# An output projection in two rounded-fp32 passes, and patches of images 2 and 3 ahead of the expert weights, in an eight-core vision tower

## The chip, the cores and the metric

The kernel runs on the 8 cores of one Trainium2 chip. Each core works on 8 of the 64 images with its own copy of the weights; the cores exchange nothing. The time of a run is that of its slowest core, in microseconds (us). Each core has five engines that run side by side, each with its own queue of instructions, in order: PE (TensorE, matmuls), ACT (ScalarE), DVE (VectorE), POOL (GpSimd) and SP (SyncE, which here only issues transfers). They wait for one another by semaphores.

## The reference, cut to what matters

Per image, 196 patches of 768 numbers become 197 tokens of 192 channels; a class row makes 198 rows. Then come a float attention with softmax, a fixed-point attention, and a layer of eight experts of which each row takes two:

```python
tokens = jnp.einsum('npi,di->npd', patches, W_map) + b_map       # 196 x 768 by 768 x 192
x = (tokens - mean) / jnp.sqrt(var + LN_EPS) * ln_w + ln_b       # over the whole image
att = softmax(q @ k / 4);  h = tokens + att @ v                  # 12 heads of 16
x = qfix(layernorm(h), 32, 16)                                   # fixed point, qfix rounds and clips
q, k, v = qfix(x @ qfix(w) + qfix(b), 16, 8)
z = qfix(qfix(q @ k, 16, 8) @ v, 16, 8)                          # 16-bit integers over 256
h = h + qfix(z @ qfix(wp, 16, 8) + qfix(bp, 16, 8), 32, 8)       # the output projection
h = h + sum over the two best experts of gate * (layernorm(h) @ expert_w + expert_b)
```

## The kernel before, in words

A core holds an image as 2 tiles of 99 rows by 192 channels. Its work is a table of some hundred named steps for each image (`step_table`), stage by stage: `load` (rounded parts of the patches), `embed`, `soft` (float attention), `qkv` and `fixed` (fixed-point attention), `route` and `experts`. `setup` steps prepare the weights once. A planner (`Plan`) simulates the queues with a cost for each step, a distance between images (`STAGGER`) and an offset for each stage (`BACK`), and so writes the order of every engine's queue, which of two engines does a step that can be done by either, and which PSUM bank it takes. There are six such tiles: two G (general), two S (scores) and two T (transposed). Steps of several images are mixed in the order, so that PE has matmuls of one image while another image is on DVE or ACT.

Numbers that PE must multiply exactly are split into a high part (rounded to `float32r`) and a low part (what is left), and multiplied in passes of the rounded kind: the tokens in three passes (`three_passes`, lines 800 to 802), the fixed products and the experts in five matmuls (lines 840 to 844). The output projection (`project`, line 997) instead multiplies plain fp32, 6 matmuls an image (3 head groups by 2 tiles), which the trace shows as 12 records. What it multiplies, `zB`, is made from PSUM by ACT (`fixed.z`, to the 16-bit `z16`) and one DVE cast (`fixed.zf`, line 1377). The heads in z lie in slots of 32 rows, of which 16 hold data and 16 are zero; `vB`, the values that z is made from, has its second 16 columns of each head cleared once.

Start-up. SP issues in this order: map weights, patches of image 0, five small tables, patches of image 1, the float attention's weights `w_a` (97 rows), then seven transfers that share the semaphore `rest_loaded` (`w_b`, `b_b`, `w_p`, `b_p`, and the router's `w_r`, `b_r` and class row). Then it waits for all of these, issues the expert weights (1.5 MB) and their biases, and only then the patches of images 2 to 7, each when its buffer (two of them) is free. PE first runs 24 matmuls on ones to keep streaming, then tokens of image 0, tokens of image 1, then `setup.pwa` (lines 899 and 900), which places `w_a`; image 0's `embed.pxT` (line 788 with `xp`) follows. DVE quantises the weights of `rest` in place in three passes (lines 1209, 1211, 1212); ACT and DVE make the parts of the patches (`load.high`, line 528; `load.low`, line 531), POOL some of the low parts.

The tail: after the last projection PE has only expert pairs left (five matmuls each), and DVE adds each pair with its gates (line 1500).

## Time and profile before

| | us |
|---|---|
| three runs: median (lowest to highest) | 388.93 (386.44 to 389.32) |
| the profiled execution | 387.06 |
| its slowest core's span, first to last instruction | 385.3 |
| spans of the 8 cores | 376.7 to 385.3 |

Each digit of the next rows is the busy share of one fortieth of the span (9.6 us) in tenths; PEclk is the TensorE clock that the chip granted, in tenths of full.

```profile
PE   7580578897999999999999999999999989999896
DVE  3441799468458996999999899989989796999885
ACT  0110657725536987786986786685775563360000
POOL 8621453013212203224012021110013020000000
PEclk9575585677569999999999999999999996999999
DMA  6609302002000200000000000000000000000001
```

The first third is a ramp, with an idle stretch in slices 4 and 5 and a clock that goes up and down; then PE is full until the end.

### The profile page before, as it was taken

To read this page: it belongs to the slowest core of one execution; us is meant where nothing else is said; L and a number is where in the kernel's file an instruction comes from. 1 tells how busy PE (TensorE), PEld (TensorE's weight loads), DVE (VectorE), ACT (ScalarE), POOL (GpSimd) and SP (SyncE) were. 2 spreads that over 40 slices of the span, in tenths; PEclk is the share of its full clock that TensorE was granted. 3 is DMA by queue.
4 is the path that set the end of the run, shared out by engine and by line. 5 is a ranking of instruction groups with operands and counts; after the bars stand their busy time and mean duration, and the time that the engine had idled before them with its cause. 6 is when DMAs were issued, how large, how long until landed. Compare 5 with 4: busy or idle time off the path is not lost. (4 is left out here: it accounts for less than half of the span.)

```text
span 385.3 us, 9045 instructions; the slowest of 8 cores (376.7 to 385.3 us)
## 1 busy us (share of the span) xinstructions
PE 343.1 (89%) x3138; PEld 264.0 (69%) x3138; DVE 308.1 (80%) x948; ACT 208.9 (54%) x376; POOL 76.6 (20%) x113
## 2 busy tenths in 40 slices
PE   7580578897999999999999999999999989999896
PEld 6580467566668778678678777777776766767663
DVE  3441799468458996999999899989989796999885
ACT  0110657725536987786986786685775563360000
POOL 8621453013212203224012021110013020000000
PEclk9575585677569999999999999999999996999999
DMA  6609302002000200000000000000000000000001
GB/s 180 193 17 283 89 3 63 3 2 63 2 0 3 64 3 1 3 2 1 3 2 3 2 2 3 0 17 3 2 17 4 0 18 0 2 18 8 9 16 32
DMA packets 10139, 10.91 MB, mean 28 GB/s; under 512 B 640, under 2 KB 9421, under 8 KB 9968
## 3 DMA queue, kind: packets, MB, share of 16 engines
q1 hardware_dynamic: 10096, 10.35, 9.5%
q8 instruction: 26, 0.43, 0.5%
q14 instruction: 17, 0.14, 0.1%
HBM read 9.13 MB, written 1.22 MB: 27 GB/s over the span
## 5 line engine op out<-in xcount | busy, mean ns | idle before, releaser
L1500 DVE SCALAR_TENSOR_TENSOR acc<-G,gate,acc 99x192 f32<-99x192 f32 x112 | 46.4, 415 | 6.1 <-PE G L844 3.1
L1284 DVE TENSOR_REDUCE nm<-S 99x4 f32<-99x788 f32 x48 | 45.3, 970 | 2.3 <-PE S L923 2.2
L1058 ACT ACTIVATE S<-S 99x800 int16<-99x800 f32 x48 | 39.9, 835 | 10.3 <-PE S L957 10.2
L1100 ACT ACTIVATE PA<-S 99x792 f32<-99x792 f32 x48 | 38.4, 830 | 9.1 <-PE S L946 8.8
L1271 DVE SCALAR_TENSOR_TENSOR stA<-hiA,Wa,S 128x396 fp32r<-128x396 f32 x48 | 29.5, 616 | 9.9 <-ACT hiA L1058 8.6
L800 PE MATMUL G<-W_map_high,XT_high 128*99 128x192 f32 x96 | 26.9, 281 | 6.5 <-POOL xTC_low L1583 5.8
L864 PE MATMUL S<-xTA,Wa 64*128 64x198 f32 x192 | 28.1, 424 | 0.4 <-ACT xTA L528 0.3
L840 PE MATMUL G<-We_high,xTC_high 128*99 128x384 f32 x64 | 25.7, 401 | 2.5 <-DVE acc L1500 1.5
L528 ACT ACTIVATE XT_high<-XT 128x594 fp32r<-128x594 f32 x14 | 9.2, 693 | 34.0 <-PE G L802 18.1
L528 DVE CAST SB<-S 99x800 f32<-99x800 int16 x44 | 26.1, 597 | 0.9 <-PE G L968 0.7
L802 PE MATMUL G<-W_map_high,XT_low 128*99 128x192 f32 x96 | 26.4, 275 | 0.0
L801 PE MATMUL G<-W_map_low,XT_high 128*99 128x192 f32 x96 | 26.3, 274 | 0.0
L1058 ACT ACTIVATE hiA<-S 128x792 fp32r<-128x792 f32 x24 | 19.9, 830 | 11.4 <-PE S L864 11.4
L968 PE MATMUL G<-PA,vA 99*32 99x198 f32 x384 | 25.4, 385 | 0.4 <-DVE zA L528 0.4
L946 PE MATMUL S<-stA 64*99 64x198 f32 x192 | 20.5, 306 | 5.1 <-DVE nm L1284 3.2
L528 ACT ACTIVATE stA<-T 2x396 fp32r<-2x396 f32 x38 | 18.6, 493 | 10.7 <-PE T L788 9.0
L864 PEld LDWEIGHTS S<-xTA,Wa 64*128 64x128 f32 x192 | 19.7, 231 | 5.4 <-issue 4.3
L800 PEld LDWEIGHTS G<-W_map_high,XT_high 128*99 128x99 f32 x96 | 18.1, 189 | 7.3 <-issue 5.9
L968 PE MATMUL G<-SB,vB 99*32 99x200 f32 x384 | 22.5, 347 | 0.1
L1560 POOL TENSOR_TENSOR rstdC<-varC,halfneg 99x2 f32<-99x2 f32 x8 | 6.6, 820 | 77.5 <-DVE varC L1338 77.5
L923 PE MATMUL S<-stA 64*99 64x198 f32 x192 | 19.3, 301 | 3.0 <-DVE stA L1271 2.5
L844 PE MATMUL G<-We_low,xTC_low 97*99 97x384 f32 x64 | 21.8, 341 | 0.0
(199 smaller groups left out, 888.5 us busy)
## 6 DMA issues: line engine op xcount, KB each, us to landing
XT<-x_dram SPq DMA_DIRECT2D x8, 588.0 KB, 6.0
SB<-w_e_dram SPq DMA_DIRECT2D x1, 1536.0 KB
out_dram<-acc SPq DMA_DIRECT2D x8, 148.5 KB
PA<-wmap_dram SPq DMA_DIRECT2D x1, 576.0 KB, 5.6
PA<-w_b_dram SPq DMA_DIRECT2D x1, 576.0 KB
Wp<-w_p_dram SPq DMA_DIRECT2D x1, 288.0 KB
hiA<-w_a_dram SPq DMA_DIRECT2D x1, 218.2 KB
addend<-pos_dram SPq DMA_DIRECT2D x1, 148.5 KB
```

The source lines that it names most:

```text
L528: return nc.scalar.activation(dst, src, ACT.Copy) if self.key == "ACT" else nc.vector.tensor_copy(dst, src)
L800: mm(dst, x_high[:, c, rows], w_high[:, c, columns], start=(c == 0), stop=False)
L801: mm(dst, x_high[:, c, rows], w_low[:, c, columns], start=False, stop=False)
L802: last = mm(dst, x_low[:, c, rows], w_high[:, c, columns], start=False, stop=(c == chunks - 1))
L840: mm(dst, x_high[:, 0, rows], w_high[:, 0, columns], start=True, stop=False)
L864: last = mm(b[:, pair, s * ROWS:(s + 1) * ROWS], Wqk[rows, g, s, :], xTA[rows, g, :], start=True, stop=True)
L968: last = mm(b[32 * j:32 * j + 32, 0:n], v[:, t, 4 * g + j, :], weights[0:T, pair, j % 2, t, :], start=(t == 0), stop=(t == 1))
L1058: return nc.scalar.activation(dst, src, ACT.Copy, scale=scale)
L1100: nc.scalar.activation(PA[0:T, (PAIRS * i + p) % D_PARTS].rearrange("p h c r -> p h (c r)"), bank(f"soft.psc{p}", i)[0:T, :, 0:2 * ROWS], ...
L1271: v.scalar_tensor_tensor(stA[:, g, s], hiA[:, (GROUPS * i + g) % D_HIGH, :, columns], low_rows[:, s:s + 1], bank(f"soft.pqk{g}", i)[:, :, ...
L1284: v.tensor_reduce(nm[:, (GROUPS * i + g) % 2, pair], scores[:, :, :, 1:], AX.X, ALU.max, negate=True)\
L1500: v.scalar_tensor_tensor(acc[:, d, t, :], bank(f"experts.pe{u}", i)[0:T, e * W:(e + 1) * W], gate[:, i % D_XTC, t, 2 * q + e:2 * q + e + 1 ...
```

## The change

It does these things.

- **Projection.** The weights are kept as `Wp_high` and `Wp_low`, and PE multiplies each in the rounded kind: 12 matmuls an image instead of 6 of plain fp32. z needs a high and a low part too; they lie side by side in the rows. `vB` now holds each head's 16 values twice (in all 32 columns), so that z comes out twice; a new step `fixed.zh` rounds `z16` to `zhB` (on DVE or ACT), and `fixed.zf` subtracts `zhB` from `z16` in the second half of each slot only, by a per-row factor of 0 or -1 (`low_rows[:, 2:3]`). The weight rows are loaded twice to match, in 8 pieces of 16 rows.
- **Setup.** Two new steps make `Wp_high` (planned on ACT) and `Wp_low` (on DVE). The raw `Wp` lies in the buffer `hiA`, so ACT's second `soft.hi` of image 0 waits for `Wp_low`. `vB` is no longer cleared. One reduce is added on DVE.
- **Transfers.** `rest` loses the router's three small ones, which follow image 2's patches with a semaphore of their own; the expert weights follow image 3's patches. SP no longer waits for `rest`.
- **Order.** PE starts with 60 matmuls on ones instead of 24. The planner's costs, `STAGGER` and `BACK` are others, so every queue has another order.

```diff
-        add(f"fixed.zf{g}", "DVE", 270, f"fixed.z{g} fixed.pout-1")
-    add("fixed.pout", "PE", 2000, "fixed.zf0 fixed.zf1 fixed.zf2 setup.bp2", "G", "fixed.o32")
+        either(f"fixed.zh{g}", {"DVE": 260, "ACT": 340}, f"fixed.z{g} " + (f"fixed.zf{g - 1}" if g else f"fixed.zf{GROUPS - 1}-1"))
+        add(f"fixed.zf{g}", "DVE", 350, f"fixed.zh{g} fixed.pout-1")
+    add("fixed.pout", "PE", 1100, "fixed.zf0 fixed.zf1 fixed.zf2 setup.wp_low", "G", "fixed.o32")
...
-    STAGGER, WINDOW = 12612.0, 50.0
+    STAGGER, WINDOW = 15278.0, 50.0
...
-        FIRST_CONSTS, ONES_MADE, FIRST_FILLERS = len(fills), len(zeros) + 2, 24
+        FIRST_CONSTS, ONES_MADE, FIRST_FILLERS = len(fills), len(zeros) + 2, 60
...
+            def weighted_high(self, i, g):
+                self.wait(f"fixed.z{g}", i)
+                if g or i:
+                    self.wait(f"fixed.zf{(g - 1) % GROUPS}", i if g else i - 1)
+                self.copy(zhB[:], z16[:, (GROUPS * i + g) % 2, :]).then_inc(engine_done[self.key]["fixed"], 1)
...
-            weights([(Wb, w_b), (bias_b, b_b), (Wp[:], w_p), (bp[:], b_p), (Wr[:], w_r), (br[:], b_r),
-                     (clsrow[:, 0, :], cls)], rest_loaded)
-            sp.wait_ge(rest_loaded, 16 * REST)
-            weights([(We, w_e), (bias_e[0], b_e[:, 0:bias_e[0].shape[1]]),
-                     (bias_e[1], b_e[:, bias_e[0].shape[1]:])], experts_loaded)
+            weights([(Wb, w_b), (bias_b, b_b), (bp[:], b_p),
+                     *((Wp[o:o + DH], w_p[o // 32 * 32:o // 32 * 32 + DH]) for o in range(0, 128, DH))], rest_loaded)
             for step, i in plan.order["SP"]:
                 if step == "experts.out":
                     result(i)
                 elif i > 1:
                     patches(i)
+                if step == "load.x" and i == 2:
+                    weights([(Wr[:], w_r), (br[:], b_r), (clsrow[:, 0, :], cls)], router_loaded)
+                if step == "load.x" and i == 3:
+                    weights([(We, w_e), (bias_e[0], b_e[:, 0:bias_e[0].shape[1]]),
+                             (bias_e[1], b_e[:, bias_e[0].shape[1]:])], experts_loaded)
...
-                        last = mm(b[0:T, t * W:(t + 1) * W], zB[:, g, t * TP:t * TP + T], Wp[:, g, :],
-                                  start=(g == 0), stop=(g == GROUPS - 1))
+                        dst, z = b[0:T, t * W:(t + 1) * W], zB[:, g, t * TP:t * TP + T]
+                        mm(dst, z, Wp_high[:, g, :], start=(g == 0), stop=False)
+                        last = mm(dst, z, Wp_low[:, g, :], start=False, stop=(g == GROUPS - 1))
...
-                copy(vB[i % D_V][:, :, :, 0:DH], v16[:].rearrange("p t (h e) -> p t h e", h=HEADS))\
-                    .then_inc(act_done["qkv"], 1)
+                twice = v16[:].rearrange("p t (h e) -> p (t h) e", h=HEADS).unsqueeze(2).to_broadcast([T, 2 * HEADS, 2, DH])
+                copy(vB[i % D_V][:].rearrange("p t h (n e) -> p (t h) n e", n=2), twice).then_inc(act_done["qkv"], 1)
...
-                v.tensor_copy(zB[:, g, :], z16[:, (GROUPS * i + g) % 2, :]).then_inc(dve_done["fixed"], 1)
+                v.scalar_tensor_tensor(zB[:, g, :], zhB[:], low_rows[:, 2:3], z16[:, (GROUPS * i + g) % 2, :],
+                                       ALU.mult, ALU.add).then_inc(dve_done["fixed"], 1)
```

The order of SP's queue at start-up, from `w_a` on, first before and then of the change. `XT` is the buffer of the patches (here image 2, then 3), `SB` receives the expert weights.

```order
L761 DMA hiA<-w_a_dram 97x576
L761 DMA PA<-w_b_dram 128x1152
L761 DMA PA<-b_b_dram 33x576
L761 DMA Wp<-w_p_dram 128x576
L761 DMA bp<-b_p_dram 99x192
L761 DMA Wr<-w_r_dram 128x16
L761 DMA br<-b_r_dram 99x8
L761 DMA clsrow<-cls_dram 1x192
L761 DMA SB<-w_e_dram 128x3072 [waits rest_loaded]
...
L751 DMA XT<-x_dram 128x6x196 [waits act_load_done,dve_load_done]
L751 DMA XT<-x_dram 128x6x196 [waits dve_load_done,act_load_done]
```

```order
L782 DMA hiA<-w_a_dram 97x576
L782 DMA PA<-w_b_dram 128x1152
L782 DMA PA<-b_b_dram 33x576
L782 DMA bp<-b_p_dram 99x192
L782 DMA hiA<-w_p_dram 16x576 x8
L772 DMA XT<-x_dram 128x6x196 [waits act_load_done,dve_load_done]
L782 DMA Wr<-w_r_dram 128x16
L782 DMA br<-b_r_dram 99x8
L782 DMA clsrow<-cls_dram 1x192
L772 DMA XT<-x_dram 128x6x196 [waits dve_load_done,act_load_done]
L782 DMA SB<-w_e_dram 128x3072
```

Image 2's patches moved from behind the expert weights to right behind `rest`, and the wait for `rest` is gone from SP.

The start of PE's queue, before and of the change. The matmuls of `W_map` are tokens of image 0 (first stretch) and image 1 (second); those on `hiA` are `setup.pwa`; `xp` is image 0's normed rows.

```order
L1031 MATMUL G<-ones 99x99 x23
L800 MATMUL G<-W_map_high,XT_high 99x192 [waits dve_load_done,dve_setup_done,addends_loaded,consts_made]
...
L848 MATMUL G<-rowsum,ones 99x1 [waits dve_embed_done]
...
L854 MATMUL G<-sqs,ones_not 99x1 [waits dve_embed_done,act_embed_done]
L855 MATMUL G<-sqs,ones 99x1
L899 MATMUL T<-hiA 64x64 [waits pool_setup_done,floats_loaded]
L900 MATMUL T<-hiA 64x32
...
L788 MATMUL G<-ident,xp 128x99 [waits dve_embed_done]
```

```order
L1055 MATMUL G<-ones 99x99 x59
L823 MATMUL G<-W_map_high,XT_high 99x192 [waits dve_load_done,dve_setup_done,addends_loaded,consts_made]
...
L922 MATMUL T<-hiA 64x64 [waits pool_setup_done,floats_loaded]
L923 MATMUL T<-hiA 64x32
...
L871 MATMUL G<-rowsum,ones 99x1 [waits dve_embed_done]
...
L877 MATMUL G<-sqs,ones_not 99x1 [waits dve_embed_done,act_embed_done]
L878 MATMUL G<-sqs,ones 99x1
...
L811 MATMUL G<-ident,xp 128x99 [waits dve_embed_done]
```

`setup.pwa`, with its wait for `w_a` (`floats_loaded`), moved from behind image 1's tokens to ahead of them.

DVE's queue around a projection's input (of image 1), before and of the change.

```order
L1301 TENSOR_TENSOR nms<-nm,nms 99x8 [waits dve_soft_done]
L1453 TENSOR_TENSOR sel<-eq,total 99x16 [waits dve_route_done]
L1377 CAST zB<-z 128x200 [waits pe_fixed_done,act_fixed_done]
L1455 SCALAR_TENSOR_TENSOR rest<-sel,pr 99x16 [waits dve_route_done]
L528 CAST SB<-S 99x800 [waits pe_fixed_done,act_fixed_done]
```

```order
L1327 CAST nms<-nm 99x8 [waits pe_soft_done,dve_soft_done]
L533 CAST zhB<-z 128x200 [waits dve_fixed_done,act_fixed_done]
L1330 TENSOR_TENSOR nms<-nm,nms 99x8 [waits dve_soft_done]
L1454 TENSOR_TENSOR sc<-G,br 99x16 [waits pe_route_done,router_loaded]
L1313 TENSOR_REDUCE nm<-S 99x4 [waits dve_soft_done,pe_soft_done]
L1406 SCALAR_TENSOR_TENSOR zB<-zhB,Wa,z 128x200 [waits pe_fixed_done,dve_fixed_done]
```

One cast became a cast and an operation on two inputs. Over the 8 images DVE has 17 of the casts to `zhB` and ACT 7, DVE has 37 instead of 44 of the 99x800 casts to `SB`, and ACT 11 instead of 4.

## Rows read from the trace of the kernel before

**Rows 1.** All cores: span and mean granted clock; core 1 is the slowest.

```profile
core 1: 385.3 us, clock 0.894
core 5: 376.7 us, clock 0.913
```

**Rows 2.** The page: busy us, share of the span, instructions.

```profile
PE 343.1 (89%) x3138; PEld 264.0 (69%) x3138; DVE 308.1 (80%) x948; ACT 208.9 (54%) x376; POOL 76.6 (20%) x113
```

**Rows 3.** Windows of core 1: length, busy us by engine, clock, DMA share, GB/s.

```profile
120.00:300.00 180.00, 175.85 (x1902) 133.44 (x1900) 165.61 (x553) 134.96 (x242) 35.01 (x42) 1.00 0.03 7
...
91.80:112.30 20.50, 19.31 (x125) 12.97 (x126) 10.72 (x31) 10.51 (x18) 3.00 (x4) 0.50 0.11 30
```

**Rows 4.** Who waited for whom: us in total, times, longest.

```profile
ACT XT_high L528 <- DMA XT<-x_dram: 15.9, 1, 15.9
...
PE G L788 <- DVE xp L1257: 12.4, 1, 12.4
```

**Rows 5.** Timeline of SP's issues: start us, us taken, transfer.

```profile
6.58 1.09 SPq L761 DMA_DIRECT2D hiA<-w_a_dram  x1
...
13.93 0.41 SPq L761 DMA_DIRECT2D Wp<-w_p_dram  x1
...
26.72 0.35 SPq L761 DMA_DIRECT2D SB<-w_e_dram  x1
...
28.20 97.44 SPq L751 DMA_DIRECT2D XT<-x_dram  x6
```

**Rows 6.** Windows of core 1 at start-up, same columns as rows 3.

```profile
18.95:26.65 7.70, 6.47 (x48) 6.17 (x47) 2.38 (x6) 1.69 (x5) 2.29 (x2) 0.72 0.06 22
29.30:39.30 10.00, 0.30 (x2) 0.25 (x2) 0.80 (x4) 0.36 (x1) 1.02 (x1) 0.55 0.99 290
```

**Rows 7.** Timeline of PE at start-up: start us, us, instruction, idle before.

```profile
1.46 6.82 PE L1031 MATMUL G<-ones 99*99 99x99 f32 x48 [1.46 <-POOL ones L1580]
...
14.05 0.45 PE L800 MATMUL G<-W_map_high,XT_high 128*99 128x192 f32 x1 [5.77 <-POOL xTC_low L1583]
...
20.14 0.34 PE L1031 MATMUL G<-ones 99*99 99x99 f32 x2
...
22.83 0.30 PE L800 MATMUL G<-W_map_high,XT_high 128*99 128x192 f32 x1 [0.75 <-DVE XT_low L531]
...
28.05 0.34 PE L899 MATMUL T<-hiA 97*64 97x64 f32 x4
...
42.25 1.33 PE L788 MATMUL G<-ident,xp 99*128 99x99 f32 x6 [12.43 <-DVE xp L1257]
```

**Rows 8.** Timeline of DVE and POOL at start-up.

```profile
29.36 0.75 DVE L1212 TENSOR_SCALAR PA<-PA 128x1152 f32<-128x1152 f32 x1
29.51 1.02 POOL L1539 TENSOR_TENSOR rstdA<-varA,halfneg 99x1 f32<-99x1 f32 x1 [4.95 <-DVE varA L1246]
...
40.37 1.82 DVE L1257 SCALAR_TENSOR_TENSOR xp<-xn,rstdA,lnb 99x384 f32<-99x384 f32 x1
...
49.71 3.45 POOL L531 TENSOR_TENSOR We_low<-SB,We_high 128x1536 fp32r<-128x1536 f32 x1 [1.27 <-ACT We_high L528]
50.25 3.33 DVE L1257 SCALAR_TENSOR_TENSOR xp<-xn,rstdA,lnb 99x384 f32<-99x384 f32 x1
```

**Rows 9.** Timeline of PE: a token pass at full clock, and one projection.

```profile
117.79 0.25 PE L801 MATMUL G<-W_map_low,XT_high 128*99 128x192 f32 x1
...
120.75 0.25 PE L801 MATMUL G<-W_map_low,XT_high 128*99 128x192 f32 x1
...
152.03 2.12 PE L997 MATMUL G<-Wp,zB 128*99 128x192 f32 x12
153.98 0.51 PE L788 MATMUL T<-ident,nms 99*98 99x99 f32 x4
```

**Rows 10.** Groups of DVE instructions: busy us, mean ns, idle before.

```profile
L1271 DVE SCALAR_TENSOR_TENSOR stA<-hiA,Wa,S 128x396 fp32r<-128x396 f32 x48 | 29.5, 616 | 9.9 <-ACT hiA L1058 8.6 <-PE G L968 1.1
L528 DVE CAST SB<-S 99x800 f32<-99x800 int16 x44 | 26.1, 597 | 0.9 <-PE G L968 0.7
L1377 DVE CAST zB<-z 128x200 f32<-128x200 int16 x24 | 6.1, 255 | 0.0
```

More of the change, by code:

```diff
@@ L133, in step_table @@
     either("qkv.mid2", {"DVE": 390, "ACT": 860}, "qkv.mid")
-    add("qkv.vB", "ACT", 530, f"qkv.v fixed.pz2-{D_V}")
+    add("qkv.vB", "ACT", 850, f"qkv.v fixed.pz2-{D_V}")
     for p in range(PAIRS):
@@ L176, in step_table @@
     for name, engine, ns, after in (
-            ("W_map", "DMA", 7000, ""), ("addends", "DMA", 4000, ""), ("rest", "DMA", 6000, "setup.addends"),
-            ("W_e", "DMA", 6000, "setup.rest"),
+            ("W_map", "DMA", 6000, ""), ("addends", "DMA", 3000, ""), ("rest", "DMA", 5000, "setup.Wa"),
+            ("W_e", "DMA", 9000, "load.x--3"),
             ("high_map", "DVE", 760, "setup.W_map"), ("low_map", "DVE", 1500, "setup.high_map"),
@@ L186, in step_table @@
         once.append((f"setup.{name}", {engine: ns}, None, None, after.split()))
+    once.append(("setup.wp_high", {"ACT": 660, "DVE": 460}, None, None, ["setup.wp2"]))
+    once.append(("setup.wp_low", {"POOL": 1700, "DVE": 460}, None, None, ["setup.wp_high"]))
     once.append(("setup.pwa", {"PE": 2000}, "T", "setup.wv", ["setup.place", "setup.Wa"]))
@@ L344, in tower @@
         We_high, We_low = (sb(f"We_{n}", [128, 2, NE * W], F32R) for n in ("high", "low"))
-        Wa = sb("Wa", [128, GROUPS * 5 * PART + 2])
-        Wp = sb("Wp", [128, GROUPS, W])
+        Wa = sb("Wa", [128, GROUPS * 5 * PART + 3])
+        Wp_high, Wp_low = (sb(f"Wp_{n}", [128, GROUPS, W], F32R) for n in ("high", "low"))
         bp = sb("bp", [T, W])
@@ L1074, in float_high_part @@
                     act.wait_ge(*done(f"soft.k{g + GROUPS - D_HIGH}", i - 1))
+                elif g == 1:
+                    act.wait_ge(*done("setup.wp_low"))
                 copy(hiA[:, (GROUPS * i + g) % D_HIGH], bank(f"soft.pqk{g}", i)[:, :, 0:2 * ROWS])\
```

43 lines of the change are left out of this document (27 added, 16 removed).

## The prediction

> **What bounds the kernel now.** I start with the spans of the cores: core 1 ends last, at 385.3 us [rows 1]; all views below are of it. The page gives PE 89% of the span and DVE 80% [rows 2], but an average says little here, so next come the windows. From 120 to 300 us PE is busy for 175.85 of 180 us at full clock and DVE for 165.61, ACT for 134.96 [rows 3]: PE bounds that stage with 4.2 us idle, and DVE follows with 14.4. The other idle time of PE lies in the ramp, and the waits name its largest piece: PE waited 12.4 us, once, for DVE's `xp` of image 0, and ACT 15.9 us, once, for a transfer of patches [rows 4]. The timelines show them to be one event. PE has nothing from 29.8 to 42.25 [rows 7]. POOL had the reciprocal deviation ready at 30.5, but DVE, done with weights at 30.1, did `xp` only at 40.37 [rows 8]. In its queue, `load.low` of image 2 stood ahead, that needed ACT's rounding, and ACT waited for image 2's patches. Those were issued at 28.20, behind 1.5 MB of expert weights, which SP held back until 26.72 for `rest` [rows 5].
>
> **The patches of images 2 and 3.** The change issues image 2 right behind `rest`. In place of `w_p` (issued at 13.93, 0.41 us [rows 5]) come `bp` and eight pieces; by the 0.41 of that issue at least and the 1.09 of `w_a` at most, SP reaches image 2 between 17.6 and 23.7 us. The DMA engines moved 290 GB/s at a share of 0.99 when full, but from 18.95 to 26.65 us only 22 GB/s at a share of 0.06, one sixteenth [rows 6]: one of 16 engines was still working off a queue of its own. Image 2 has a sixteenth of its 588 KB there as well, 37 KB or 1.7 us at 22 GB/s, so it lands about 28.4 instead of 38.9 us. ACT can use it only when tokens of image 1 have freed the buffer, later than that (below). This wait is gone.
>
> **Late next: `w_a`.** PE now has `setup.pwa` ahead of image 1's tokens, so PE waits for `w_a`. In the kernel before it came so late in PE's queue (28.05 [rows 7]) that no wait shows its landing. Bounds: issue ended at 7.7, and all of `rest`, queued behind it, was there at 26.65. If the one slow engine carries all of `w_a`, its 218 KB take 9.9 us at 22 GB/s; a sixteenth of the 1.0 MB of `rest` behind it takes 2.9 us; so it lands near 23.5. I take that, the row being an exact sixteenth.
>
> The Trainium skill (DMA: Bandwidth & Descriptors, section "Why a DMA increments its semaphore by 16 and not by 1") says that the number of engines of a transfer is the largest up to 16 that divides its outermost dimension, which for 97 rows is one. The share of 0.06 agrees. A `w_a` spread over all 16 would be there by 15 us, and the start-up gain below would be some 3 us larger.
>
> **Start-up, worked out.** 60 matmuls on ones end at 1.46 + 60 x 0.284 = 18.5 at the latest (24 took 6.82 [rows 7]); tokens of image 0 take 3.3 to 6.1 us (14.05 to 20.14 at half clock [rows 7]; 36 x 0.09 at full [rows 9]) and end between 17.4 and 24.6. Before about 23.5 PE has nothing to follow them with, so neither the late end nor a higher clock from the 36 extra matmuls changes much. From 23.5: `pwa` 1.8 (all that PE did from 28.05 to its stop at 29.8 took 1.75 [rows 7]), tokens of image 1 5.5 (they lay between 22.83 and 28.05 before [rows 7]), to 30.8; squares and variance 0.8 (before, POOL began 1.5 after 28.05 [rows 8]); POOL 1.0; `xp` 0.6 to 1.8 (0.616 for a like operation [rows 10], 1.82 here [rows 8]). PE takes up `xp` at 34.2 instead of 42.25: **-8**. Not all of it is safe: the weight passes that DVE did while PE and DVE were short of work (3.2 us) now partly follow `xp`, and `Wp_low` and a reduce are new (0.8); against that, three of the parts of `Wb` went from DVE to ACT and POOL (1.5). I count these as even. Ends: -12 (the whole wait goes) and -3 (gap refilled by DVE's setup work and a later tokens pass). Expert weights: issued some 4 us after image 2 instead of 1.5 before, they land about 36 us; POOL worked on them at 49.71 [rows 8], behind ACT, so they are covered by 12 us.
>
> **The projection on PE.** Now: from 152.03 to the next start at 153.98, 1.95 us for 12 records [rows 9]. After: 12 rounded matmuls of the same 192 columns. The nearest row is the token pass of the same shape: 33 from 117.79 to 120.75, 0.090 each [rows 9], so 1.08. Saved 0.87 an image, **-7.0** for eight, all at places where PE is full.
>
> **The projection's inputs.** DVE: 24 casts of 0.255 go (-6.1); 17 casts to `zhB` come (+4.3); 24 two-input operations come, not in the trace in this shape; between the cast of the same shape, 0.255, and the two-input operation on 396 elements from PSUM, 0.616 [rows 10], I take 0.36, half of the elements of the latter plus a fixed part (+8.6; ends 6.1 and 14.8); 7 casts to `SB` fewer (7 x 0.597 = -4.2 [rows 10]). Net +2.6, other swaps about zero. ACT gets `vB` twice as wide, 7 `zhB` and 7 `SB`, some 11 us, less what moved to DVE; its slack from 120 to 300 us is 45 us [rows 3], which hides it unless the slack is not where it is needed. The longer chain (z, zh, zf, with one `zhB` for three groups) costs a queue slot, not PE time, as other images' matmuls stand between.
>
> What does PE's saving become? In the full stage PE falls by 4.4 and DVE rises by about 2; DVE's idle falls from 14.4 to about 8 in the shorter stage. Both then are 95% busy in queues fixed in order, and each waits for the other in turn. I take **-4** of the -7 (ends 0 and -7).
>
> **Sum**, against the profiled execution's 387.06 us (span 385.3 and 1.8 around it): 387.06 - 8 - 4 = 375. The median of the runs, 388.93, is 1.9 higher than this execution; I add half of that: **376 us**.
>
> **The rivals.**
> - *Both savings in full, and the clock with them.* From 91.8 to 112.3 us PE worked 19.3 us at half clock [rows 3]; at full it would need about half. Core 5 had a mean clock of 0.913 against 0.894 and a span 8.6 us shorter [rows 1]. With a shorter gap at start the ramp may be granted full clock earlier: 387 - 9 - 7 - 6 = 365 us. Against it: PE still idles some 6 us before `w_a`, and the ramp's gaps of image 0 and 1 stay. Chance 0.22.
> - *DVE takes over as the bound.* If the new operation costs 0.6, DVE gains 9 us and PE's saving is all lost: only start-up is left, 387 - 8 + 1 = 380 us. Chance 0.15.
> - *Start-up gives little* (DVE's setup work fills the gap): 387 - 3 - 2 = 382 to 386 us. Chance 0.08.
> - *POOL and DVE collide.* `xp`, which reads two SBUF inputs, took 3.33 us instead of about 0.6 while POOL was at its 3.45 us operation [rows 8]. `zB` was a one-input cast and is such an operation now, 24 times. POOL is busy for 35 of 180 us [rows 3], so some 5 of 24 meet it, at up to 2.7 us: 13 us at most, in the stage where DVE is nearly full: 387 - 8 + 7 = 386 us. The Trainium skill (GPSIMD Engine Reference, section "Key points") has the contention for DVE instructions with two SBUF inputs; the trace agrees. Chance 0.06.
> - *Slower: the clock stays at half for longer.* The new order may leave PE sparser in the ramp (image 1 and 2 spread by the larger distance), and 6 us of nothing before `w_a` starts it cold. PE loses up to 9.7 us for each 20.5 us at half clock [rows 3]. Half clock to 140 instead of 112 us costs 13 and eats the whole gain; this is the point from which it decides; to 155, 387 - 12 + 20 = 395 us. Chance 0.07.
> - The change not doing what it says has no room beside these: the order of SP's queue is plain.
>
> The forecast, 370 to 380 us, has the remaining 0.42.
>
> **Numbers.** About 1% is what a measurement of this kernel can tell from no change (385.0 to 392.8). Below 385: 0.42 + 0.22 + 0.15 + half of the next two, 0.07 = 0.86; I say 0.85 faster, 0.08 the same, 0.07 slower. The range takes in the first rival's 365 and the third's 385: 364 to 386, leaving some 0.06 below and 0.12 above.
>
> **What would show it.** Patches of image 2 land at 27 to 30 us, and no wait for them over 3 us. PE waits at `pwa` for `w_a` until 22 to 25 us. PE takes up `xp` at 32 to 37 us. A projection occupies PE for 1.0 to 1.2 us; the two-input operation takes 0.3 to 0.45 us. In the full stage PE idles more than 2.5% and DVE is over 93% busy. Wrong would be: full clock from another time than 90 to 115 us (by far the largest lever), `xp` after 38 us, or DVE waits that grow by more than 5 us in the full stage.

## The result and the profile after

The changed kernel was timed in turn with the kernel before on one chip: 389.8 us median against 386.5, ratio 1.0066 with a 95% interval of 1.0034 to 1.0097. It is slower by 0.7%, inside the 1% that the prediction called no change; 376 was forecast, in a range of 364 to 386. (In some executions the cores of one die run at a lower clock and take longer: the ratios leave these out, the medians beside them do not, and the profiles of runs 8, 9, 12, 13 and 15 below are of such executions, so they are read for places and single operations.)

The spans of the cores come first, as in [rows 1]. Before they lay between 376.7 and 385.3 us; now two cores are far below and the slowest is above.

```profile
core 2: 371.8 us, clock 0.936
core 3: 386.3 us, clock 0.890
```

Then core 3's page, busy us first, against [rows 2]: DVE rose by 9.5 us and PE by 7.1, where PE was to fall. The windows, columns as in [rows 3], tell why: from 120 to 300 us PE was granted a mean clock of 0.93 instead of 1.00, and it idles 7.2 us instead of 4.2.

```profile
PE 350.2 (91%) x3212; PEld 269.7 (70%) x3212; DVE 317.6 (82%) x961; ACT 212.3 (55%) x381; POOL 87.7 (23%) x120
...
PEclk9968855695599999975959999999999899999999
```

```profile
120.00:300.00 180.00, 172.81 (x1837) 129.40 (x1835) 162.56 (x529) 131.93 (x236) 39.17 (x47) 0.93 0.03 7
```

In the clock's row the 7, 5, 5 of slices 18, 19 and 21 are new; before, nothing lay between slice 12 and the 6 at slice 34.

**Start-up** went nearly as worked out. SP's issues (start, us taken) show image 2's patches at 17.88 instead of 28.20 [rows 5], ahead of the expert weights. PE's timeline (start, us, instruction, idle before and who ended it) shows the wait for `w_a` and the one for `xp`:

```profile
17.88 0.55 SPq L772 DMA_DIRECT2D XT<-x_dram  x1
...
22.98 1.93 SPq L782 DMA_DIRECT2D SB<-w_e_dram  x1
```

```profile
22.80 0.49 PE L922 MATMUL T<-hiA 97*64 97x64 f32 x4 [4.26 <-DMA hiA<-w_a_dram]
...
33.90 0.73 PE L811 MATMUL G<-ident,xp 99*128 99x99 f32 x6 [2.38 <-DVE xp L1286]
```

`xp` is taken up at 33.90 against 42.25 [rows 7]. But DVE's timeline right behind it is crowded with setup work, and one of its operations, beside two of POOL, took 2.99 us instead of 0.75 [rows 8, for the same shape]:

```profile
34.20 0.75 DVE L1240 TENSOR_SCALAR PA<-PA 128x1152 f32<-128x1152 f32 x1
...
35.87 2.99 DVE L1241 TENSOR_SCALAR PA<-PA 128x1152 f32<-128x1152 f32 x1
```

**A projection** now lasts 1.15 us, 147.10 to the next start at 148.25, against 1.95 [rows 9]. Its inputs (groups of DVE: busy us, mean ns, idle before) cost more than I took:

```profile
147.10 0.33 PE L1021 MATMUL G<-Wp_high,zB 128*99 128x192 f32 x1
...
148.25 0.51 PE L811 MATMUL T<-ident,nms 99*98 99x99 f32 x4
```

```profile
L1406 DVE SCALAR_TENSOR_TENSOR zB<-zhB,Wa,z 128x200 fp32r<-128x200 f32 x24 | 10.3, 430 | 0.1
...
L533 DVE CAST zhB<-z 128x200 fp32r<-128x200 int16 x17 | 4.7, 277 | 0.6 <-ACT z L1082 0.4
```

**Where the clock falls.** On every core PE stands still for 1.57 us at one place between 178 and 192 us, ahead of the third `soft.pz` of image 4. On core 2, the fastest, the timelines of PE, DVE and POOL show it:

```profile
180.19 0.90 PE L991 MATMUL G<-PA,vA 99*32 99x198 f32 x16 [1.57 <-DVE hm L1347]
```

```profile
176.52 1.40 DVE L1503 TENSOR_SCALAR den<-den 99x2 f32<-99x2 f32 x1
177.84 0.46 DVE L533 CAST XT_high<-XT 128x594 fp32r<-128x594 f32 x1
178.22 0.15 DVE L1505 RECIPROCAL den<-den 99x2 f32<-99x2 f32 x1
178.29 0.18 DVE L1340 RECIPROCAL rden<-G 99x8 f32<-99x8 f32 x1
178.41 1.44 DVE L1511 TENSOR_TENSOR gate<-sel,den 99x16 f32<-99x16 f32 x1
179.77 0.28 DVE L1347 TENSOR_TENSOR hm<-G,rden 99x128 f32<-99x128 f32 x1
```

```profile
176.46 1.44 POOL L536 TENSOR_TENSOR XT_low<-XT,XT_high 128x594 fp32r<-128x594 f32 x1
178.38 1.44 POOL L536 TENSOR_TENSOR XT_low<-XT,XT_high 128x594 fp32r<-128x594 f32 x1 [0.47 <-DVE XT_high L533]
```

Two operations of 2 and 16 numbers a row took 1.40 and 1.44 us; the first takes 0.17 us at its median over the eight images. Both end when POOL's operation ends (177.92 and 177.90, 179.85 and 179.82). `hm`, which frees the bank that PE waits for, stood behind them. The Trainium skill (SBUF — State Buffer, section "Who interferes with whom") calls the port pair that DVE and POOL share an exclusive lock: who issues first has it for the whole instruction, and the other is blocked. By that, a small operation of DVE ends just behind POOL's long one, and the trace agrees, with 0.02 and 0.03 us. Behind the stop the clock falls, on each core within 4 us of its start; on core 1 (PE's stop ends at 181.3):

```profile
175.00:180.00 5.00, 4.73 (x58) 3.61 (x56) 4.43 (x18) 3.61 (x6) 2.61 (x3) 1.00 0.02 5
...
185.00:190.00 5.00, 5.00 (x42) 3.58 (x42) 3.88 (x11) 3.70 (x8) 2.97 (x5) 0.50 0.00 0
190.00:195.00 5.00, 5.00 (x29) 3.48 (x29) 2.38 (x9) 2.37 (x4) 1.51 (x2) 0.50 0.01 3
```

I kept one table through all experiments, from PE's records and the clock's, means over the 8 cores in us: from the second token matmul to image 0's first soft `pz`; from there to the start of the last projection; from there to PE's end; and the time at half clock after 115 us, without the very end.

| kernel | start | middle | tail | half clock |
|---|---|---|---|---|
| before | 53.2 | 274.9 | 34.5 | 9 |
| after | 50.9 | 272.6 | 37.7 | 20 |

The mean core gained only 1 us of the 10 or more expected (image 0's tokens, too, begin 0.6 us later behind 60 matmuls on ones), and the slowest core lies 6.5 us over the mean of the spans instead of 4.9.

That one execution is no accident. Each run lists the spans of its eight cores, so the mean core (the mean of the eight spans) can be had for all executions that the ratios keep: 381.0 us before (80 executions) and 380.5 after (14), while the slowest core lies 3.3 us over the mean before and 7.2 after. So the mean core is as fast as before, and the whole loss is spread between the cores. The spread is the clock's: over the eight cores of the changed kernel the time at half clock in the whole span runs from 48 us (core 2) to 85 (core 3), and a line through the eight points rises by 0.40 us of span for each of them and misses none by more than 1.1 us. (In the ramp, before 115 us, the half clock had shrunk, from 61 to 47 us on the mean core.)

### The profile page after: what moved, and what is told of

Its sections match the earlier page's. It is cut to its first block and busy times, and to the rows that moved or that the text cites. A ratio compares the mean times of both kernels' runs of the same rounds, so it can differ in the third digit from the quotient of the medians.

```text
span 386.3 us, 9250 instructions; the slowest of 8 cores (371.8 to 386.3 us)
## 1 busy us (share of the span) xinstructions
PE 350.2 (91%) x3212; PEld 269.7 (70%) x3212; DVE 317.6 (82%) x961; ACT 212.3 (55%) x381; POOL 87.7 (23%) x120
## 5 line engine op out<-in xcount | busy, mean ns | idle before, releaser
L887 PE MATMUL S<-xTA,Wa 64*128 64x198 f32 x192 | 29.9, 448 | 0.2 <-DVE stA L1300 0.2
L863 PE MATMUL G<-We_high,xTC_high 128*99 128x384 f32 x64 | 25.3, 396 | 4.1 <-DVE sel L1499 1.1
L991 PE MATMUL G<-PA,vA 99*32 99x198 f32 x384 | 26.3, 395 | 2.1 <-DVE hm L1347 1.6
L824 PE MATMUL G<-W_map_low,XT_high 128*99 128x192 f32 x96 | 25.3, 263 | 0.0
L825 PE MATMUL G<-W_map_high,XT_low 128*99 128x192 f32 x96 | 25.2, 263 | 0.0
L969 PE MATMUL S<-stA 64*99 64x198 f32 x192 | 21.5, 316 | 4.0 <-DVE nm L1313 2.1
L887 PEld LDWEIGHTS S<-xTA,Wa 64*128 64x128 f32 x192 | 21.4, 248 | 5.0 <-issue 3.4
L533 DVE CAST SB<-S 99x800 f32<-99x800 int16 x37 | 23.5, 635 | 1.4 <-ACT S L1082 1.1
L946 PE MATMUL S<-stA 64*99 64x198 f32 x192 | 20.6, 306 | 3.9 <-DVE nm L1313 3.3
L969 PEld LDWEIGHTS S<-stA 64*99 64x99 f32 x192 | 13.7, 184 | 12.6 <-issue 7.0
L866 PE MATMUL G<-We_high,xTC_high 128*99 128x384 f32 x64 | 21.7, 340 | 0.0
L864 PE MATMUL G<-We_low,xTC_high 128*99 128x384 f32 x64 | 21.7, 339 | 0.0
```

The source lines that it names most:

```text
L863: mm(dst, x_high[:, 0, rows], w_high[:, 0, columns], start=True, stop=False)
L864: mm(dst, x_high[:, 0, rows], w_low[:, 0, columns], start=False, stop=False)
L866: mm(dst, x_high[:, 1, rows], w_high[:, 1, columns], start=False, stop=False)
L887: last = mm(b[:, pair, s * ROWS:(s + 1) * ROWS], Wqk[rows, g, s, :], xTA[rows, g, :], start=True, stop=True)
L969: last = mm(s[0:T, h, t * ROWS:(t + 1) * ROWS], stA[rows, g, 1, pair, tile_rows(t)], stA[rows, g, 0, pair, :], start=True, stop=True)
L991: last = mm(b[32 * j:32 * j + 32, 0:n], v[:, t, 4 * g + j, :], weights[0:T, pair, j % 2, t, :], start=(t == 0), stop=(t == 1))
```

## The experiments

The change has three parts that can be had apart: the transfers, the projection, and the order of the queues, which the planner made anew. In the first four runs the old or the new order was kept row for row, and new steps were put in ahead of their users; the new order brings its 60 first matmuls on ones, the old one its 24.

**1. Transfers alone.**

```diff
-            sp.wait_ge(rest_loaded, 16 * REST)
-            weights([(We, w_e), ...], experts_loaded)
...
+                if step == "load.x" and i == 3:
+                    weights([(We, w_e), ...], experts_loaded)
```

> The kernel before, with every engine's queue and the projection as they were; only SyncE's issues differ: the patches of images 2 and 3 ahead of the expert weights, and no wait for the biases and projection weights. Theory 1 (the new order of the queues opens a stall of PE near 180 us behind which the clock falls, and that eats the savings): this kernel has none of that order, so image 2's patches land near 28 us, PE takes up the first image's xp some 6 us sooner, no stretch at half clock appears between 112 and 300 us, and the time is 380 to 383 us. Theory 2 (the lighter projection itself lowers the clock): the same time, 380 to 383. Theory 3 (the start-up gain is lost later in the start-up, to set-up work on DVE and to DVE beside POOL): 385 to 387, with the first image's first weighted sum (soft.pz) of PE less than 2 us sooner than before.

378.8 us, ratio 0.979 (0.974 to 0.984): lower than any of the theories had it. (The router's small transfers moved as in the change, which the cut above leaves out; `w_p` stayed one piece.)

**2. Projection alone, old order.** The high part `zh` on DVE ahead of each `zf`, old transfers.

> The changed projection (two rounded passes, high and low parts of z side by side) in the order of the queues of the kernel before and with its transfers; the new steps are put in just ahead of the step that uses them. Theory 1 (order): the projection slot of PE falls from 1.95 to 1.1 us, eight times, no new stretch at half clock, 380 to 383 us. Theory 2 (the lighter projection itself lowers the clock): stretches of 10 us or more at half clock appear between 140 and 204 us as in the changed kernel, 386 to 390 us. Theory 4 (DVE's 24 added casts take it back): no new half clock, but PE's idle time behind DVE grows by some 5 us, 385 to 388 us.

394.0 us, ratio 1.020 (1.016 to 1.024). All three theories put it lower.

**3. Both, old order.**

> Projection and transfers as changed, but every queue in the order of the kernel before (the new steps put in just ahead of their users, the set-up product of the head weights behind image 1's tokens again, 24 matmuls on ones at the start). Theory 1 (order): the savings of both add up and nothing takes them back: 375 to 379 us, no half clock between 140 and 300 us. Theory 2: new half clock in 140 to 204 us, 383 to 388. Theory 3 (start-up gain lost): the time of the kernel with the projection alone, within 1 us.

386.3 us, ratio 1.001 (0.998 to 1.004). The savings do not add up, so theory 1 falls for this run, which has none of the new order.

**4. New order and transfers, old projection.**

> The changed kernel's order of the queues, its transfers and its 60 first matmuls on ones, with the projection of the kernel before (one plain fp32 matmul per group and image half, no zhB, no parts). Theory 1 (order): the stall near 180 us and the long half-clock stretches behind it are there as in the changed kernel, 390 to 396 us (the changed kernel plus the 7 us that its projection saves on PE). Theory 2 (the lighter projection lowers the clock): no half clock between 140 and 204 us, 380 to 384 us.

389.9 us, ratio 1.012 (1.006 to 1.018).

| time, us | old projection | new projection |
|---|---|---|
| old order, old transfers | 385.7 (before) | 394.0 |
| old order, new transfers | 378.8 | 386.3 |
| new order, new transfers | 389.9 | 389.8 (after, timed apart) |

The transfers are worth 7 to 8 us with either projection. The new projection costs 8 us in the old order, with either transfers, and nothing in the new one. The new order costs 11 us with the old projection and 2 to 3.5 with the new (by the ratios and by the medians). And the half clock near 190 us is in run 4 as well, on all eight cores and behind the same 1.57 us stop, so it comes with the order and not with the lighter matmuls (theory 2 falls).

| kernel | start | middle | tail | half clock |
|---|---|---|---|---|
| 1 | 45.0 | 274.7 | 34.1 | 8 |
| 3 | 45.3 | 283.6 | 34.7 | 17 |
| 4 | 49.9 | 276.6 | 38.4 | 16 |

Run 4 against run 1: of 11 us, 5 are lost at start-up, 2 in the middle and 4 in the tail, where 29 expert pairs instead of 27 are left behind the last projection. My theory 1 had the stop as the main cost of the order; it is the smallest of the three. Run 3 against run 1: the loss is all in the middle, 9 us, though its projections last 1.2 us instead of 1.95.

**5. to 7. What of the projection costs.** In the old order with new transfers: the high part on ScalarE, written into `zB` itself (5); the old projection with each cast made twice on DVE (6); the new matmuls with no high part at all (7; it leaves out the split of z, so its output is another, and PE does the same matmuls).

```diff
-                self.copy(zhB[:], z16[:, (GROUPS * i + g) % 2, :])
+                self.copy(zB[:, g, :], z16[:, (GROUPS * i + g) % 2, :])   # 5, in ACT's queue
+                v.tensor_copy(zhB[:, g, :], z16[...])                     # 6, ahead of the cast to zB
-                v.scalar_tensor_tensor(zB[:, g, :], zhB[:], low_rows[:, 2:3], z16[...], ALU.mult, ALU.add)
+                v.tensor_copy(zB[:, g, :], z16[...])                      # 7
```

> As the run with both parts of the change in the old order of the queues (386.3 us), but each group's high part of z is made by ScalarE right behind its copy of z (written into zB itself, where the low part's operation then works in place), so that DVE's queue has 24 operations of 257 ns less. Theory A (DVE has no room: every added us of DVE between 150 and 330 us stops PE): 379 to 381 us, PE's idle time back near that of the run with the transfers alone. Theory B (what costs is the longer chain z, high part, low part, projection, which is as long here): 385 to 388 us. Theory C (the two rounded passes themselves cost PE time elsewhere): 385 to 388 us.

> The run with the transfers alone (378.8 us) plus nothing but 24 more casts on DVE, each the same cast of z as the one behind it (255 ns), into a tile that nobody reads. The projection is the old one. Theory A (DVE's added work is the cost): 384 to 388 us, with new half-clock stretches behind PE's waits for DVE. Theory B (chain): the cast lies in the same chain, so 382 to 386. Theory C (the rounded passes): 379 to 380 us.

> As the run with both parts in the old order (386.3 us), but no high part is made and zB is a plain cast of z (255 ns, the old operation), so the low half of the rows holds z again and the output differs; PE does the same 96 rounded matmuls. It leaves DVE's queue as long as before the change. Theory A (DVE's added work is the cost): 371 to 374 us, the transfers' gain plus the 6 us that the projection's slots lose on PE. Theory C (the rounded passes cost elsewhere): 383 to 387. If PE's saving is worth nothing because DVE sets the pace anyway: 378 to 380.

377.3 (ratio 0.978), 376.5 (0.977) and 377.1 us (0.978). Run 5 takes the whole 9 us back, as theory A said; run 6 contradicts it, since 6 us more on DVE cost nothing. And run 7 shows that the saving on PE, with DVE as light as before, is worth under 2 us in the time.

On the mean core it is another matter: there run 7 is 5.4 us under run 1 (367.4 against 372.8), most of the 6.4 that the lighter slots save. The time does not show it, because in each of these executions one core stays behind, at 374.6 to 376.0 us, where the next has at most 371.4. In the profiled one the fastest and the slowest read:

```profile
core 4: 364.6 us, clock 0.939
core 6: 375.4 us, clock 0.895
```

So PE's saving is real, and what keeps it from the time is a core that runs longer at half clock: core 6 has 17 us of it after 115 us, core 4 none.

**11, 12, 15, 16. Sum or chain?** All in the order of run 3. Run 11 is run 7 with 24 casts that nobody needs (it and run 15 leave out the split of z too). Run 12 is run 3 with `zh` written in place. Run 16 is run 12 with the next step of DVE moved between `zh` and `zf`. Run 15 is run 7 with 24 longer operations that nobody needs.

```diff
+                v.scalar_tensor_tensor(zhB[:], spent[:, 0:320], low_rows[:, 2:3], spent[:, 320:640], ALU.mult, ALU.add)  # 15
                 v.tensor_copy(zB[:, g, :], z16[...])
```

> As the run with the new projection matmuls and no high part (377.1 us): zB is a plain cast, the low half of the rows holds z again, so the output differs. Added: 24 casts of 255 ns on DVE, each just ahead of the cast to zB, into zhB, with the same wait for the previous group as the high part has; nothing waits for them alone. DVE's added work is 6.1 us, as in the run with each cast twice and the old projection (376.5). Theory A2 (DVE's added work counts as soon as PE's slots are short): 382 to 386 us. Theory B (it is the chain: low part waits for high part, which waits for z, on the same engine): 376 to 379 us.

> As the run with both parts in the old order of the queues (386.3 us): the high part stays on DVE just ahead of the low part, but goes into zB itself, and the low part works in place, so that the high part waits for the last projection instead of for the previous group's low part. It differs from the run with the high part on ScalarE (377.3) only in the engine. If the single buffer zhB was the cost: 378 to 381 us. If DVE's added time was (theory A2) or the wait of one DVE step for the one right ahead of it: 384 to 388 us.

> As the run with the new projection matmuls and a plain cast to zB (377.1 us; the low half of the rows holds z again, so the output differs). Added: 24 operations on DVE of two inputs from a weight tile, 320 elements, some 0.55 us each, ahead of each cast, into a tile that nobody reads: DVE has the added time of the high part, the low part and the wait between them (13 us), but no step waits for another of these. Theory A3 (the sum of DVE's added time, free up to some 6 us and dear beyond): 384 to 388 us. Theory B (the wait of one step for the one right ahead of it): 376 to 379 us.

> As the run with the high part made in zB on DVE (386.0 us), with one step of DVE moved between the high part and the low part of each group (the step that stood behind the low part), so that the low part no longer waits for the step right ahead of it. DVE's work is the same. Theory B: 378 to 382 us. Theory A3: 384 to 388 us.

In the groups of DVE (columns as above) the added operations of runs 3 and 15 read:

```profile
L1589 DVE SCALAR_TENSOR_TENSOR zB<-zhB,Wa,z 128x200 fp32r<-128x200 f32 x24 | 10.2, 426 | 1.0 <-DVE zhB L716 0.2
...
L716 DVE CAST zhB<-z 128x200 fp32r<-128x200 int16 x24 | 6.2, 257 | 0.1
```

```profile
L1591 DVE SCALAR_TENSOR_TENSOR zhB<-W_map_high,Wa 128x320 bf16<-128x320 f32 x24 | 13.1, 548 | 0.3
```

And the timeline of run 3 shows a second cost: an operation usually starts 0.08 us before the one ahead of it ends; `zB`, which waits for `zhB`, starts 0.03 us behind its end. That is 0.11 us, 24 times.

```profile
158.78 0.26 DVE L716 CAST zhB<-z 128x200 fp32r<-128x200 int16 x1
159.07 0.43 DVE L1589 SCALAR_TENSOR_TENSOR zB<-zhB,Wa,z 128x200 fp32r<-128x200 f32 x1
159.41 0.17 DVE L1668 SCALAR_TENSOR_TENSOR rest<-sel,pr 99x16 f32<-99x16 f32 x1
```

| run | added to DVE over 24 plain casts, us | time, us | ratio to before | mean core, us |
|---|---|---|---|---|
| 1 (old matmuls) | 0 | 378.8 | 0.979 | 372.8 |
| 6 (old matmuls) | 6.1 | 376.5 | 0.977 | 372.5 |
| 7 | 0 | 377.1 | 0.978 | 367.4 |
| 5 | 4.0 | 377.3 | 0.978 | 371.2 |
| 11 | 6.2 | 375.9 | 0.974 | 370.3 |
| 16 | 10.3 | 382.7 | 0.992 | 376.9 |
| 3, 12 | 10.3 and 2.6 of waits | 386.3, 386.0 | 1.001, 0.998 | 380.7, 379.3 |
| 15 | 13.1 | 385.9 | 1.000 | 380.9 |

Run 15 has no chain and costs as much as run 3, so theory B falls and so does the single `zhB` (run 12). It is the sum. In the time up to 6 us are free, the next 4 cost some 6, the next 3 again some 3. (Run 16 could be read as the chain; with run 15 it is the 2.6 us of waits that it saves.) The mean core says it with less of a step: with the old matmuls 6 us are free, but with the new ones 4 to 6 us already cost 3 to 4, and 13 cost 13. DVE has room only as long as PE has not been relieved.

**8. to 10. What of the order costs.** The changed kernel with `setup.pwa` behind image 1's tokens (8); with POOL's low parts of image 7 later (9); with the planner's old numbers (10).

```diff
+        plan.order["PE"].remove(("setup.pwa", 0))                              # 8
+        plan.order["PE"].insert(plan.order["PE"].index(("embed.ptok", 1)) + 1, ("setup.pwa", 0))
+        pool[at:at] = [("load.low0", 7), ("load.low1", 7)]                     # 9: behind soft.H0 of image 4
-    STAGGER, WINDOW = 15278.0, 50.0                                            # 10, and BACK likewise
+    STAGGER, WINDOW = 12612.0, 50.0
```

> The changed kernel with one step moved: PE's set-up product of the head weights (which waits for w_a) stands behind image 1's tokens instead of ahead of them. If that wait is what delays the first image's xp (34.6 us on the mean of the cores against 32.3 in the run with the transfers alone), image 1's tokens start near 22.5 instead of 25.5 us, xp near 32.5, and the time is 387 to 389 us; if DVE's and ScalarE's set-up work holds xp and the first q, k products anyway, tokens start sooner but pqk0 stays at 38 to 39 us and the time stays at 389 to 390.

> The changed kernel with two steps of POOL moved: the low parts of image 7's patches (1.44 us each), which ran at 176.5 to 179.8 us on core 2 beside DVE's two small gate operations (99x2 and 99x16, 1.40 and 1.44 us there instead of 0.16) and ahead of the hm step that PE's stop of 1.57 us waited for, come behind soft.H0 of image 4 (some 6 us later). If that meeting of POOL and DVE makes the stop, and the stop brings the half clock behind it (3 to 20 us on every core), the stop is gone, the half clock between 176 and 205 us gets shorter by 10 us on most cores, and the time is 384 to 387 us. If the half clock has another cause, the stop goes but the time stays at 388 to 390.

> The changed kernel (its steps, costs, transfers, 60 first matmuls), with only the planner's eight distances and its stagger set back to the numbers of the kernel before, so that the planner makes an order of its own from them. Theory O (the numbers, which let the images start farther apart and hold the experts back, cost at start-up and in the tail what they save in the middle): pqk0 starts near 35 us, 27 pairs of experts are left behind the last projection, and the time is 380 to 385 us. If the steps themselves cost (as in the run with both parts in the old order, 386.3): 385 to 390 us.

Run 8: 388.7 us, ratio 1.008; on the mean of the cores `xp` is taken up 3.1 us sooner (31.5 against 34.6) and image 0's first soft `pz` comes 2.7 us sooner, and the time is the same. The wait for `w_a` is real, and what it gives back at start-up does not reach the slowest core. Run 9: 388.3 us (too few executions were left for a ratio); the 1.57 us stop was gone, and another of 2.58 us had come behind another operation of POOL (at 186.6 us on core 4, where the first had been at 180.2). Here it is on core 0:

```profile
188.25 0.64 PE L868 MATMUL G<-Wb_high,xTB_high 128*99 128x384 f32 x1 [2.58 <-POOL xTB_low L541]
```

On all eight cores 7 to 10 us at half clock now begin at this stop, within 2 us of its end. The clock moved with the stop, which speaks for the stop as its cause, but the time could not show it. Run 10: 389.0 us, ratio 1.005: theory O falls. The old numbers bring the old tail back (33.3 us), with a start of 49.4 and a middle of 282.4 like run 3's: for a DVE this full the planner finds no order that is short in all three.

**13, 14, 17, 18. Is it the stops that bring the clock down?** Matmuls on ones were put into them, written to a bank of T that is free.

```diff
+                if (step, i) in MORE:
+                    spare = vacant(*next step that fills a T bank)[0:T, 0:T]
+                    for _ in range(MORE[step, i]):
+                        mm(spare, ones[:], ones[:], start=True, stop=True)
```

> As the run with both parts in the old order of the queues (386.3 us), with 5 matmuls on ones in each of three stops of PE: ahead of the turned xp of images 5 and 6 and ahead of the fifth soft scores of image 5 (0.93, 0.87 and 0.83 us on core 4). The stretches of half clock of 7 to 11 us that begin at 205 to 210 us on all cores follow the last two. If the stops bring them: they are gone or 3 us long, and the time is 381 to 384 us. If not: they stay, 386 to 388 us.

Run 14 is run 3 with three stops filled: 381.8 us, ratio 0.988 (0.983 to 0.993), 4.5 us less. On core 4 run 3 reads as follows, first the timeline, then the windows:

```profile
202.15 0.53 PE L994 MATMUL G<-ident,xp 99*128 99x99 f32 x4 [0.87 <-DVE o L1596]
203.51 0.61 PE L1152 MATMUL S<-stA 64*99 64x198 f32 x8 [0.83 <-issue]
204.60 1.57 PE L1174 MATMUL G<-PA,vA 99*32 99x198 f32 x16 [0.48 <-DVE zA L716]
```

```profile
205.00:210.00 5.00, 5.00 (x46) 3.06 (x38) 2.08 (x8) 1.86 (x3) 0.61 (x1) 0.50 0.01 3
210.00:215.00 5.00, 5.00 (x36) 3.69 (x33) 3.59 (x9) 3.41 (x6) 0.58 (x1) 0.51 0.00 0
```

and run 14 at the same place of the program:

```profile
198.28 1.12 PE L1266 MATMUL T<-ones 99*99 99x99 f32 x10
199.23 0.51 PE L994 MATMUL G<-ident,xp 99*128 99x99 f32 x4
199.58 1.04 PE L1266 MATMUL T<-ones 99*99 99x99 f32 x10
200.58 0.62 PE L1152 MATMUL S<-stA 64*99 64x198 f32 x8
201.67 0.90 PE L1174 MATMUL G<-PA,vA 99*32 99x198 f32 x16 [0.47 <-DVE zA L716]
```

```profile
202.00:207.00 5.00, 4.86 (x71) 3.52 (x63) 3.83 (x14) 3.98 (x8) 0.67 (x1) 1.00 0.00 0
207.00:212.00 5.00, 4.91 (x47) 3.88 (x45) 5.00 (x13) 3.98 (x8) 2.03 (x3) 1.00 0.02 3
```

The half clock at 205 to 220 us, on all eight cores of run 3, is on none of run 14. DVE's work was the same, so of the 8 us that run 3 loses against run 1, some half came back with the filled stops. A stop does not bring half clock each time: run 14's cores still stand for 1.18 us at 301 to 308 us, and two of the eight have half clock behind it; behind a stop of 0.8 us at some 150 us, in both runs, none has any.

> The changed kernel with 9 matmuls on ones (99 columns, some 0.17 us each at full clock) put ahead of the third soft.pz of image 4, into a bank of T that is free, so that PE works through its 1.57 us stop there instead of standing still. Nothing else waits for them. If the stop brings the half clock behind it: no or shorter half clock between 180 and 205 us on most cores, 385 to 388 us. If the half clock has another cause (the lighter work of the stretch): the same half clock, 389 to 391 us.

388.5 us, ratio 1.010 (1.004 to 1.016, from two executions): no gain. The profile fits that: the half clock behind the filled stop was gone on seven cores, yet three cores had 14 us of it from 168 us on, as core 3 of the changed kernel has, and these were the slowest. One stop filled is not enough where the slowest core counts.

> Both parts of the change in the old order of the queues with the high part on ScalarE (377.3 us), and matmuls on ones in six stops of PE (4 ahead of a turned z of image 3, 4 and 3 ahead of the turned xp of images 5 and 7, 5 ahead of the fifth soft scores of image 5, 3 ahead of the fixed q, k products of image 6, 7 ahead of the turned rows of image 5's router), into free banks of T. If the stops bring what half clock is left at 204 to 211 and 344 us and the projection's saving then shows: 372 to 375 us, 2 to 3 us below the other run of this pair. If it is worth nothing: the same time as the other, 375 to 377.

> The kernel before with the new transfers alone (378.8 us, old projection), and matmuls on ones in its three stops (4 ahead of a turned z of image 3, 3 ahead of the fixed q, k products of image 6, 8 ahead of the turned rows of image 5's router, 0.78, 0.56 and 1.35 us on core 4). The 6 to 11 us at half clock that begin at 301 to 306 us on all eight cores follow the last one. If the stop brings them: they are gone, 375 to 377 us. If not: 378 to 380.

374.5 us, ratio 0.973 (0.969 to 0.976), and 377.5 us, ratio 0.970 (0.966 to 0.975; its ratio is of three executions with a median of 373.8): equal within their intervals, and the two lowest ratios of all. Run 18 has the old projection, so with the stops filled the new one is worth nothing in the time, nor on the mean core (369.5 in run 17, 369.1 in run 18). Against run 1, run 18 gains 3 us by the ratios, and the two intervals just touch; against run 5, run 17 gains 2, which the intervals do not separate. Run 1 has a stop that ends at 299.9 us on core 4 and half clock behind it; run 18 has neither. Timeline and window of run 1, window of run 18, and run 18's clock by fortieths:

```profile
299.91 0.53 PE L789 MATMUL G<-ident,x 99*128 99x99 f32 x4 [1.35 <-DVE acc L1501]
```

```profile
301.00:306.00 5.00, 5.00 (x26) 3.96 (x28) 2.41 (x11) 1.59 (x4) 0.00 (x0) 0.51 0.00 2
```

```profile
301.00:306.00 5.00, 4.93 (x51) 4.22 (x49) 4.89 (x13) 3.55 (x6) 1.19 (x2) 1.00 0.01 2
```

```profile
PEclk9695765795599999999999999999999999999999
```

| kernel | start | middle | tail | half clock |
|---|---|---|---|---|
| 5 | 45.6 | 272.7 | 34.8 | 5 |
| 14 | 45.3 | 278.1 | 34.9 | 5 |
| 17 | 45.8 | 270.4 | 33.9 | 0 |
| 18 | 44.9 | 270.8 | 34.1 | 0 |

## Why the prediction was wrong

In short: the sum lacked a price for DVE's new work, one for the new order and one for the clock in the full stage, and it took the start-up's other changes as even. None of the signs that I had named for being wrong came (full clock on core 3 from 107 us, `xp` at 33.90, PE's waits for DVE in the full stage 3.1 us longer on the mean core), and one of those for being right missed: DVE was to be over 93% busy in the full stage and was 90% on core 3 (162.56 of 180 us). So the loss came by ways that I did not watch.

**Image 2's patches and `w_a`: right.** Issued in the bounds given, no wait for image 2's patches left, `w_a` waited for until 22.80 us against the 23.5 worked out from a sixteenth. The Trainium skill (DMA: Bandwidth & Descriptors, section "Why a DMA increments its semaphore by 16 and not by 1") had named one engine for 97 rows; this landing agrees with it.

**Start-up, -8: the transfers give it, the kernel does not keep it.** Run 1 gains 7 to 8 us. In the changed kernel `xp` is 8.4 us earlier than on core 1 before, which was the latest of its cores; on the mean over the cores it is 5.4, at the first q, k products 2.5, and at image 0's first soft `pz` 1.7. The step that failed is "I count these as even": setup work of DVE, POOL beside it and the new order of PE put 5 us back (run 4 against run 1: 1.5 us at `xp`, 4.6 at the first q, k products, 5.3 at the soft `pz`, so most of it between `xp` and q, k). `xp` itself came as worked out, at 34.6 us on the mean core for the 34.2 forecast; the 42.25 that I set it against was the latest core's, and the mean was 40.0.

**The projection's slot, -7: nearly right** (1.15 us for the 1.08 forecast, and 6 us saved over eight). **DVE net +2.6: mis-sized.** The two-input operation took 0.43 us, not 0.36, and the page shows +9.5. **-4 of -7 kept: failed.** Run 7 shows the saving worth under 2 us in the time even with DVE untouched (5.4 on the mean core), and in the old order the new projection costs 8 us instead of giving 4. I had "each waits for the other in turn", and priced it as a fraction of the saving; but with PE relieved, 13 us of new work on DVE cost 13 on the mean core, more than all that PE saves. The rival "DVE takes over as the bound", put at 0.15 and at 380 us, named the mechanism and allowed it only to eat PE's saving.

**The order of the queues: not in the sum.** I took "other swaps about zero". It costs 11 us with the old projection and 2 to 3.5 with the new. (That it fits the new one better as the planner's answer to a heavier DVE is my reading, and no run shows it.) Its tail, 3 us longer, had been left unread.

**The clock: right lever, wrong place.** The rival of a longer half clock looked only at the ramp's end, 112 us. The full stage was taken as safe at 1.00 [rows 3], and there the changed kernel lost it, 20 us a core instead of 9. The collision of POOL and DVE, priced at up to 13 us for `zB`, passed `zB` by (its 24 operations took 0.41 to 0.66 us on core 3) and hit other operations (the gates' and the weights'); through a bank it made a stop of PE, behind which the clock fell. And the sum had no term for the spread of the cores: the mean core lost nothing, the slowest lies 7.2 us over it instead of 3.3.

What stays open: why some cores (3 in the changed kernel; 1, 4 and 5 in run 13) fall to half for 14 us at 168 us and others don't, though all have the same stop of 0.4 us some 11 us earlier; why a stop has half clock behind it on one core and not on another; and how the 5 us that the new order costs at start-up divide between the place of `setup.pwa` (moving it back brought 2.7 us, run 8), DVE's setup work and POOL.

## What to carry to other kernels

Before a second engine is given work to relieve the first, measure its slack on the chip: 24 idle operations on it cost one run. Measure it with the first engine already relieved: here 6 us were free with the old matmuls, and with the new ones 13 cost 9 in the time and 13 on the mean core. Judge a part by a run that freezes the order of all queues; a planner that answers the change moves more than the change does. Where the time is that of the slowest core, look at the mean core beside it: a part can be worth 5 us there and nothing in the time. Where PE is full, look for its few stops of 0.8 to 1.6 us and fill them: 15 to 26 small matmuls on ones were worth 2 to 5 us by the ratios (run 14 clearly, run 18 barely, run 17 within the noise), one stop alone nothing (run 13).

## What the runs showed of the hardware

- Stops of PE of 0.8 to 1.6 us, one or three close together in a stage where PE is 94 to 98% busy, had 3 to 20 us at half clock behind them on all eight cores (before, after, runs 1, 3, 4), but not each stop: one of 0.78 us at some 150 us had none on any core (before, run 1), and one of 1.18 us at some 300 us had it on two of eight (runs 7 and 14). With the stops filled the half clock was gone: on 8 of 8 cores at 205 us (run 14), and after 101 us on all cores but for the very end (runs 17 and 18).
- The same program draws different clocks on its eight cores: spans from 371.8 to 386.3 us, for 10 and 27 us of half clock after 115 us; over the eight cores a span is 0.40 us longer for each us at half clock. In run 17, with none, they lie between 365.3 and 370.4.
- DVE's one-input operations meet POOL too: 99x2 took 1.40 us, with 0.17 at its median, and 128x1152 took 2.99, where it takes 0.75 alone.
- A DVE operation that waits for the one right ahead of it loses 0.11 us (run 3).
